# Quantised feed-forward stage and rotary cross-attention of a two-layer decoder: work moved between VectorE, ScalarE and GpSimd, and its order changed

## The edit

In the third attention VectorE divides the attention output by its row sums (`o_n`) before it sums the squares, no longer after; the rest of the split of the context (`c_low`) and the addition of the two rotary products go to GpSimd.

In the feed-forward's first block VectorE keeps the statistics; the reciprocal root is taken by GpSimd for four sequences at once, and with it an offset `-mean * rstd`; the norm itself is a ScalarE activation; the maxima are taken of four sequences at a time, and the order of norms and weights on each engine is a new one. In the second block the clip goes to GpSimd, which first zeroes the 64 unused partitions of the last hidden chunk, and VectorE takes the maximum of three chunks at once. In the third block ScalarE scales the last two of six chunks. Loops of the first and second block's VectorE and of the third block's ScalarE are unrolled, and the stores count on one semaphore.

```diff
 # third attention, VectorE (the sums of squares moved behind this)
                     dve.tensor_tensor(o_n[:].rearrange("p (h d) -> p h d", d=HD), o_rows[:, :, 0:HD],
 ...
+                if live(PR) and late:
+                    dve.wait_ge(squared, b + 1)
+                    dve.tensor_reduce(sum_sq[:], squares[:]..., op=ALU.add).then_inc(summed, 1)
+                    dve.tensor_tensor(mean_sq[:], sum_sq[:], k.rms_eps[:], ALU.add).then_inc(rms_eps, 1)
-                if live(XN) and split and late:
-                    dve.wait_ge(c_high_done, b + 1)
-                    dve.tensor_tensor(c_low..., c_t..., c_high..., ALU.subtract).then_inc(c_low_done, 1)
-                        dve.tensor_tensor(by_cos[:], by_cos[:], by_sin[:], ALU.add).then_inc(turned, 1)
 # third attention, GpSimd
+                if live(XN) and split and late:
+                    pool.wait_ge(c_high_done, b + 1)
+                    pool.tensor_tensor(c_low..., c_t..., c_high..., ALU.subtract).then_inc(c_low_done, 1)
                 if live(PR) and rotated:
 ...
                     last.then_inc(sin_done, 1)
+                    if late:
+                        pool.wait_ge(cos_done, b + 1)
+                        pool.tensor_tensor(by_cos[:], by_cos[:], by_sin[:], ALU.add).then_inc(turned, 1)
 # feed-forward, first block, GpSimd: for each unit u of 4 sequences
+                    pool.tensor_tensor(var_eps[:, at], mean_var[:, at, 1], eps, ALU.add)
+                    pool.tensor_tensor(rstd[:, at], var_eps[:, at], k.minus_half[:, 0:U], ALU.pow)
+                    pool.tensor_tensor(offset[:, at], mean_var[:, at, 0], rstd[:, at], ALU.mult)
+                    pool.tensor_scalar(offset[:, at], offset[:, at], -1.0, None, ALU.mult)
 # first block, ScalarE
+                        act.activation(xn_all[:, b // U, b % U * D:(b % U + 1) * D], x[:, b, :],
+                                       ACT.Identity, bias=offset[:, b:b + 1], scale=rstd[:, b:b + 1]
+                                       ).then_inc(xn_done, 1)
+                norms(0, B // 2)
 ...                                   # scales the three weights
+                norms(B // 2, 3 * B // 4)
 ...                                   # integers of the three weights
+                norms(3 * B // 4, B)
 # first block, VectorE
-                        dve.tensor_scalar(seq(flat, b), seq(x, b), mean, rstd, ALU.subtract, ALU.mult)
-                        dve.tensor_reduce(dst, seq(flat, b), axis=AX.X, op=ALU.max, ...)
+                statistics(0, B // 2)
 ...                                   # maxima of the three weights
+                statistics(B // 2, 3 * B // 4)
+                clip(0, "gate")
+                clip(1, "up")
+                statistics(3 * B // 4, B)
+                clip(2, "down")
+                for u in range(UNITS):
+                    dve.wait_ge(xn_done, U * u + U)
+                    dve.tensor_reduce(seq_max[:, U * u:U * u + U],
+                                      xn_all[:, u, :].rearrange("p (s d) -> p s d", d=D), axis=AX.X,
+                                      op=ALU.max, apply_absolute_value=True).then_inc(xn_maxed, 1)
 # second block, GpSimd
+                pool.memset(hidden[rows(IC - 1):P, :, (IC - 1) * UT:IC * UT], 0.0).then_inc(zeroed, 1)
+                for u in range(UNITS):
+                    pool.wait_ge(scaled, u + 1)
+                    pool.tensor_scalar(xn_all[:, u, :], xn_all[:, u, :], ROUND - QMAX - 1.0,
+                                       ROUND + QMAX, ALU.max, ALU.min).then_inc(clipped, 1)
 # second block, VectorE
-                        dve.tensor_scalar(unit(xn_all, u), ...).then_inc(clipped, 1)
-                                dve.tensor_reduce(*former, axis=AX.X, op=ALU.max, ...)   # each chunk
+                    dve.tensor_reduce(hidden_max[:, 2 * u + half:2 * u + half + 1],
+                                      hidden[:, u, 3 * half * UT:(3 * half + 3) * UT], axis=AX.X,
+                                      op=ALU.max, apply_absolute_value=True).then_inc(hidden_maxed, 1)
+                        if i == 3:
+                            peak(u, 0)
+                    peak(u, 1)
 # third block, VectorE
-                        for r, lo, hi in parts:      # all six chunks
+                        h = hidden_part(t, P, 0, (IC - 2) * UT)
+                        dve.tensor_scalar(h, h, act_inverse[:, 1:2], ROUND, ALU.mult, ALU.add)
 # third block, ScalarE, one unit ahead of its conversion to integers
+                    for i in (IC - 2, IC - 1):
+                        act.activation(h, h, ACT.Copy, bias=ROUND, scale=act_inverse[0:rows(i), 1:2]
+                                       ).then_inc(h_rest_scaled, 1)
```

More of the change, by code:

```diff
@@ L591, in body @@
                                       ALU.add).then_inc(qk_done, 1)
[L592 to L599, removed]
                 if live(PV):
@@ L608, in body @@
                                       ).then_inc(o_n_done, 1)
+                if live(PR) and late:
+                    b = t - PR
+                    dve.wait_ge(squared, b + 1)
+                    waits(dve, rms_done, b)
+                    dve.tensor_reduce(sum_sq[:], squares[:].rearrange("p (h d) -> p h d", d=HD),
+                                      axis=AX.X, op=ALU.add).then_inc(summed, 1)
+                    dve.wait_ge(summed, b + 1)
+                    dve.tensor_tensor(mean_sq[:], sum_sq[:], k.rms_eps[:], ALU.add).then_inc(rms_eps, 1)
                 if not rotated:
@@ L621, in body @@
                                       ALU.subtract).then_inc(xn_low_done, 1)
-                if live(XN) and split and late:
-                    b = t - XN
-                    dve.wait_ge(c_high_done, b + 1)
[L625 to L629, removed]
                 if live(PV) and turn_by_dve:
@@ L634, in body @@
                     dve.tensor_copy(o_t[:].rearrange("p c t -> p (c t)"), o_tp).then_inc(o_t_done, 1)
-                if live(PR) and rotated:
+                if live(PR) and rotated and not late:
                     b = t - PR
@@ L638, in body @@
                     dve.wait_ge(cos_done, b + 1)
[L639 to L642, removed]
-                        dve.tensor_tensor(by_cos[:], by_cos[:], by_sin[:], ALU.add).then_inc(turned, 1)
+                    waits(dve, qkt_p_done, b)
+                    dve.tensor_tensor(qk_rot[:], by_cos[:], by_sin[:], ALU.add).then_inc(rot_done, 1)
                 if late:
@@ L787, in body @@
                                        ).then_inc(x_biased, 1)
+                if live(XN) and split and late:
+                    b, xp = t - XN, (phase - XN) % 2
+                    pool.wait_ge(c_high_done, b + 1)
+                    waits(pool, v_p_done, b - 1)
+                    pool.tensor_tensor(c_low[:, xp, :, :].rearrange("p c t -> p (c t)"),
+                                       c_t[:, xp, :, :].rearrange("p c t -> p (c t)"),
+                                       c_high[:, xp, :, :].rearrange("p c t -> p (c t)").bitcast(F32),
+                                       ALU.subtract).then_inc(c_low_done, 1)
                 if live(PR) and rotated:
@@ L800, in body @@
                     last.then_inc(sin_done, 1)
+                    if late:
+                        pool.wait_ge(sin_done, b + 1)
+                        pool.wait_ge(cos_done, b + 1)
+                        pool.tensor_tensor(by_cos[:], by_cos[:], by_sin[:], ALU.add).then_inc(turned, 1)
                 if live(SC) and by_position:
@@ L1477, in quantised_ffn @@
         with ExitStack() as part:
-            norm = Norm(part, nc, name, sem)
+            stats = sb("stats", [P, 2, 6], F32, part)
+            mean_var = sb("mean_var", [P, B, 2], F32, part)
+            var_eps = sb("var_eps", [P, B], F32, part)
+            rstd = sb("rstd", [P, B], F32, part)
+            offset = sb("offset", [P, B], F32, part)
             names = ("gate", "up", "down")
@@ L1490, in quantised_ffn @@
             (tails, chain, sig_exp, inverted, w_scaled, clipped_w, ints_done, turned, copied,
-             diag_done, row_done, xn_done, xn_maxed, x_maxed, x_turned, x_taken, x_spread) = map(
+             diag_done, row_done, mean_done, eps_added, rstd_done, scaled_mean, offset_done, xn_done,
+             xn_maxed, x_maxed, x_turned, x_taken, x_spread) = map(
                  sem, ("tails", "chain", "sig_exp", "inverted", "w_scaled", "clipped_w",
-                       "ints_done", "turned", "copied", "diag_done", "row_done", "xn_done",
+                       "ints_done", "turned", "copied", "diag_done", "row_done", "mean_done",
+                       "eps_added", "rstd_done", "scaled_mean", "offset_done", "xn_done",
                        "xn_maxed", "x_maxed", "x_turned", "x_taken", "x_spread"))
-            before = 9
-            halves = ((0, before), (before, B - before))
             last_rows = rows(IC - 1)
@@ L1535, in _, with norms @@
                 pool.wait_ge(tails, 2)
```

(101 more changed lines are left out.)

## The computation

```python
# layer 1 cross-attention (h = layernorm(x), c = context)
q, (k, v) = h @ Wq, split(c @ Wkv)              # 16 heads of 16
q, k = rope(rms_norm(q, q_w), pos), rope(rms_norm(k, k_w), pos)
x = x + (softmax(q k^T / 4) v) @ Wo

# layer 1 feed-forward
def act_quant(x, clip):                          # ONE scale for the whole tensor
    s = sigmoid(clip) * max(abs(x)) / 127
    return clip_(round(x / s), -128, 127) * s
xq   = act_quant(layernorm(x), clip_x)
gate = xq @ wq(w_gate).T ; up = xq @ wq(w_up).T  # wq: one scale for each row, 704 rows
h    = act_quant(silu(gate) * up, clip_down)
x    = x + h @ wq(w_down).T
```

## Baseline

| what | value |
|---|---|
| time, median of 3 runs (lowest, highest) | 1440.68 us (1438.05, 1443.99) |
| the profiled execution, its own time | 1437.35 us |
| its span | 1435.6 us |
| busy, whole span: TensorE, VectorE, ScalarE, GpSimd | 1192.8, 1133.6, 700.0, 553.2 us |
| stretch 900 to 1165 us (third attention): the same four | 228.05, 218.59, 171.91, 76.91 us, granted clock 0.97 |
| stretch 1226 to 1340 us: the same four | 47.20, 87.35, 55.75, 27.31 us, granted clock 0.70 |
| stretch 1340 to 1436 us: the same four | 60.87, 80.60, 44.33, 36.37 us, granted clock 0.83 |
| feed-forward: first block, second block, third block begin at | 1244.2, 1299.3, 1376.7 us |
| GpSimd, third attention: product by sines, 128x256 | 725 ns |
| GpSimd, third block: addition, 128x256 | 1160 ns mean (0.80 us each in the last four) |
| GpSimd, first block: memset of 64x256 | 0.31 us |
| ScalarE, second block: Copy with scale, 128x1024 | 1142 ns |
| VectorE, third attention: c_low 128x256, addition 128x512 | 0.42, 0.68 us |

### Its profile

The page is one execution under the profiler, slowest core; times in us unless marked ns, Lnnn a source line. Parts: engine busy times, 40 slices in busy tenths (PEclk is TensorE's granted clock), DMA queues, the critical chain, the costliest instruction groups (busy, mean ns, idle before and its releaser), DMA issues. The chain is left out here.

```text
span 1435.6 us, 43933 instructions
## 1 busy us (share of the span) xinstructions
PE 1192.8 (83%) x15329; PEld 937.9 (65%) x15334; DVE 1133.6 (79%) x2980; ACT 700.0 (49%) x1700; POOL 553.2 (39%) x1003
## 2 busy tenths in 40 slices
PE   2899999997996769689999999589999999415756
PEld 2677777775885757577777777477777777312323
DVE  4788888855997985568888888578888888596987
ACT  0455555552442122145555555367666776246733
POOL 3677777754226751232222212133232322240027
PEclk9999999997998559899999999799999999857978
DMA  8998000000110116300000000000000000100003
GB/s 276 374 343 291 0 0 0 2 2 27 45 40 23 63 71 191 100 22 14 15 15 15 15 8 3 16 16 16 11 15 15 15 15 6 62 0 1 1 15 103
DMA packets 80784, 81.07 MB, mean 56 GB/s; under 512 B 5617, under 2 KB 77041, under 8 KB 80369
## 3 DMA queue, kind: packets, MB, share of 16 engines
q1 hardware_dynamic: 70704, 65.75, 14.1%
q0 software_dynamic: 3072, 8.39, 1.8%
q10 hardware_dynamic: 6912, 5.71, 1.2%
HBM read 31.87 MB, written 47.97 MB: 56 GB/s over the span
## 5 line engine op out<-in xcount | busy, mean ns | idle before, releaser
L498 DVE TENSOR_REDUCE l0a_neg_max<-l0a_scores 128x4 f32<-128x512 f32 x128 | 79.5, 684 | 21.5 <-PE l0a_scores L371 21.4
L806 POOL TENSOR_SCALAR_AFFINE_SELECT l0a_probs_t<-l0a_probs_t 128x512 f32<-128x512 f32 x128 | 95.4, 745 | 0.0
L498 DVE TENSOR_REDUCE l1x_neg_max<-l1x_scores 128x4 f32<-128x512 f32 x128 | 82.2, 685 | 15.8 <-PE l1x_scores L359 15.8
L797 POOL TENSOR_TENSOR l0a_by_sin<-l0a_qk,tables 128x256 f32<-128x256 f32 x64 | 57.2, 916 | 77.0 <-DVE l0a_qk L590 77.0
L498 DVE TENSOR_REDUCE l1a_neg_max<-l1a_scores 128x4 f32<-128x512 f32 x128 | 79.3, 683 | 6.3 <-PE l1a_scores L371 6.3
L797 POOL TENSOR_TENSOR l1x_by_sin<-l1x_qk,l_rope 128x256 f32<-128x256 f32 x64 | 45.1, 725 | 101.5 <-ACT l1x_qk L716 101.5
L513 DVE TENSOR_TENSOR l1a_probs_t<-l1a_probs_t,tables 128x512 f32<-128x512 f32 x128 | 82.3, 685 | 0.9 <-ACT l1a_probs_t L675 0.9
L675 ACT ACTIVATE l0a_probs_t<-l0a_scores 128x512 f32<-128x512 f32 x128 | 69.8, 614 | 21.7 <-PE l0a_scores L399 21.7
L135 POOL TENSOR_TENSOR l1a_var_eps<-l1a_mean_var,eps 128x1 f32<-128x1 f32 x32 | 6.1, 191 | 190.1 <-DVE l1a_mean_var L129 190.0
L675 ACT ACTIVATE l1a_probs_t<-l1a_scores 128x512 f32<-128x512 f32 x128 | 66.1, 603 | 21.8 <-PE l1a_scores L399 21.8
L1857 POOL TENSOR_TENSOR x_all<-x_all,l1f_addend 128x256 f32<-128x256 f32 (+1 forms) x32 | 36.4, 1160 | 100.9 <-DVE l1f_addend L1821 100.4
(11 more groups left out here) (398 smaller groups left out, 3964.3 us busy)
## 6 DMA issues: line engine op xcount, KB each, us to landing
rows_in<-zeros SPq DMA_DIRECT2D x16, 2048.0 KB, 17.4
l0f_xn<-rows_in SPq DMA_DIRECT2D x39, 128.0 KB, 2.3
rows_out<-l0f_y ACTq DMA_DIRECT2D x39, 128.0 KB, 2.0
l0x_c_t<-in_ctx_t SPq DMA_DIRECT2D x32, 128.0 KB, 2.1
l1x_c_t<-in_ctx_t SPq DMA_DIRECT2D x32, 128.0 KB, 2.1
out<-x_all SPq DMA_DIRECT2D x8, 512.0 KB, 2.9
x_all<-in_x SPq DMA_DIRECT2D x1, 3584.0 KB, 13.0
L_experts_sb<-in_L_experts SPq DMA_DIRECT2D x1, 2048.0 KB, 10.9
```

Source lines behind the costliest of these rows:

```text
L498: dve.tensor_reduce(neg_max[:, g, :], score_banks[g][:].rearrange("p (j s) -> p j s", j=4), axis=AX.X, op=ALU.max, negate=True).then_inc(m ...
L797: last = pool.tensor_tensor(dst[:, :, :, f, :], src[:, :, :, 1 - f, :], sin[:, :, f, :][:, :, None, :].broadcast_to([P, 2, H, HD // 2]), A ...
L806: pool.affine_select(probs_t[:, g, :, :], probs_t[:, g, :, :], [[0, 4], [1, S]], ALU.is_ge, 0.0, base=0, channel_multiplier=-1).then_inc(z ...
```

## Forecast, written ahead of the run

The attention was taken as bound by TensorE's wait for o_n, then ScalarE's exponentials; the feed-forward's first two blocks by VectorE. Gains of 19 + 13 - 1 + 4 = 35 us gave 1406 us, range 1393 to 1423.

## Timing with the edit

The kernel now needs 2.4% less time.

| kernel | median, us | lowest to highest, runs |
|---|---|---|
| before | 1439.37 | 1436.06 to 1443.99, 4 |
| after | 1404.72 | 1404.42 to 1406.93, 4 |

The ratio of after to before is 0.976, with a 95% interval of 0.9732 to 0.9788: the kernel is faster by 34.65 us. The profiled execution of after took 1406.93 us (span 1405.2), that of before 1437.35 us (span 1435.6). These two differ by 30.4 us of span, 4 us less than the medians do; the stages are compared within them.

A forecast was written before the change was run, and what follows sets the result against it.

The forecast's parts named there:

- The four terms: Gains predicted for the third attention (19 us) and the feed-forward's first (13), second (-1) and third (4) blocks, 35 us in all.
- The attention, predicted 19 us: Third attention: TensorE's wait for o_n goes, ScalarE's exponentials cap the gain at 0.71 us; 0.62 taken over 31 rounds.
- GpSimd's share: Third attention: GpSimd, busy 77 of 265 us, takes on some 2.2 us a round, at 725 ns for 256 columns.
- The feared way to a slower kernel: Third attention: late c_low on GpSimd and slower GpSimd work cost 1.7 us a round, giving 1456 us; slower had chance 0.04.
- The first block, predicted 13 us: Feed-forward's first block: VectorE is the chain; the 12.9 us norm leaves it, maxima shrink, waits for single reciprocal roots end.
- The predicted 9 us for the maxima: Feed-forward's first block: VectorE's maxima shrink from 13.0 us to an estimated 9.
- The second block, predicted -1 us: Feed-forward's second block: 4 us saved in rounds, but GpSimd's memset delays the first clip and the last joint maximum is longer.
- The steady rounds: Feed-forward's second block: VectorE is full at 8.1 us a round; joint maxima and the moved clip save some 0.5 us each.
- The third block, predicted 4 us: Feed-forward's third block: VectorE's 18.8 us of scaling falls by a third; the chain of conversion, product and addend stays.

## Afterwards

### Why the prediction was right, and where sizes were off

**The main cause.** Predicted were 1406 us, measured 1404.72: the kernel became 34.65 us faster (from 1439.37 us). By the two profiles about 19 us of that come from the third attention and about 14 from the feed-forward's first block. In the attention it is the order on VectorE. With the divided output `o_n` put ahead of the sum of squares, and nothing else changed, the kernel took 1422.6 us beside 1442.8 on the same chip, and the attention 308.1 us instead of 326.1. With the attention's whole change and the old feed-forward it took 1420.7 us and 307.3. With only the two operations moved to GpSimd it took 1430.9 us and 319.8, and TensorE waited its 0.65 us a round for `o_n` as before.

**The total is closer than its terms.** The four terms, predicted 19, 13, -1 and 4 us, sum to 35, and the medians gave 34.65. In the two profiles the same stages gained 18.6, 13.9, -2.2 and 0.9 us, 31.2 in all. The two large terms were sized well; that the total met the medians within half a microsecond is partly luck.

**The attention, predicted 19 us, measured 18.6.** The prediction read a round as TensorE waiting 0.64 us for `o_n`, and as capped by the exponentials that must end before the next scores, which would allow 0.71 us. It counted on 0.62 us a round; the round fell from 9.43 to 8.78 us, and TensorE's wait is now for the exponentials, 0.25 us a round. The prediction named the reorder and the moved work in one breath. The runs part them: by the attention's length the order alone gains 17.9 us, the moves alone 6.3, both 18.8; by the medians of the kernel it is 20.2, 11.9 and 22.1. Once the order is right, moving `c_low` and the addition adds 0.9 or 1.9 us, no more than runs of one kernel differ among themselves.

**GpSimd's share, predicted 2.2 us more a round, measured 2.0** (0.72 and 1.27 us). The feared way to a slower kernel, that `c_low` comes too late, did not come about: it ends at 1003.40, and TensorE begins to load it at 1003.97, so some 0.6 us were to spare. (The 1456 us given for that way do not follow from its own terms: a loss of 34 us in the attention less the 16 us of the other stages gives 1459.) What did happen is a hold: the norm on VectorE, 0.41 us before, takes 1.32 us in each round, and ends 0.16 us behind the rotary addition that runs on GpSimd (1007.52 to 1008.79). It costs nothing, since VectorE then waits for scores all the same, 0.41 us as in before.

**The first block, predicted 13 us, measured 13.9.** The reason given, that VectorE is the chain there and the norm leaves it, fits: VectorE's busy time fell by 13.2 us (48.99 to 35.80), ScalarE's rose from 14.65 to 30.90 beside it. The predicted 9 us for the maxima were 9.10. But the comparison with 13.0 us of before was misleading: those are lengths that overlap their neighbours. With maxima of one sequence in the new place, all 32 take 10.54 us from start to end, and the block grows by only 0.5 us, so the joining is a side matter. The rest is the norm's 12.9 us of VectorE, the waits for single reciprocal roots (1.6 us in all in before), and the new order and unrolled loops. None of these was tried by itself; that the norm is the largest is argued from these rows.

**The second block, predicted -1 us, measured -2.2.** The term that was mis-sized is the start. The prediction priced the memset (an estimated 4 us; from 0.31 us for 256 columns it would be 5.0; measured 3.51) but not GpSimd's clips, which take 3.62 us each where VectorE's took 0.69; the first product came 5.2 us later than before. With the first two clips given back to VectorE it came 2.1 us later than before, the block took 76.2 us instead of 79.5 and the kernel 1401.9 us. So the two clips are 3.1 us of the 5.2, and 2.1 are left with the memset still in front. The steady rounds were sized well: predicted 0.5 us shorter, measured 8.10 us (the fifth products of two units in before, at 1331.32 and 1339.42) to 7.39 or 7.45. Of that 0.55 us are the clip (a round is 7.99 us with all clips on VectorE), which leaves about 0.1 us for the joint maxima and the unrolled loop together.

**The third block, predicted 4 us, measured 0.9** in the two profiled executions. VectorE's scaling fell from 18.8 to 10.8 us, more than the third that was counted; what was mis-sized is how much of it the block would show. Over more profiles the gain is larger, and the block's length goes with TensorE's granted clock, a share of full speed:

| third block | length in us, granted clock, in four profiles each | mean |
|---|---|---|
| as before | 59.0 at 0.76, 59.3 at 0.73, 61.0 at 0.70, 60.9 at 0.70 | 60.0 |
| new | 58.0 at 0.71, 57.3 at 0.74, 56.7 at 0.74, 57.6 at 0.71 | 57.4 |

The mean gain is 2.6 us, and at like clocks 2 to 3 us. In the two profiles compared first, TensorE was granted less in after and was busy 39.15 us instead of 36.14 with the same 192 products. That the lower clock took the rest is argued from these rows, and was not tried.

### What to carry to other kernels

Ask first which wait on the engine that sets the round ends last, and what stands ahead of its producer in the producer's queue. Here an exchange of two neighbouring pieces of work gave nearly all of the attention's gain (17.9 of 18.8 us of its length), 1.1 us a round of work less on the same engine gave 6.3, and both together gave no more than the next cap allowed. When a part is measured alone, compare the stage and the medians: here they gave the moves a third and over a half of the order's gain. An operation that pays on a slower engine in steady rounds may cost at the start of a block, where nothing hides its latency. And a fast VectorE operation placed beside a long GpSimd one may last as long as that one does.

### What the runs showed of the hardware

GpSimd's price hangs on the operation: 1.27 us for an addition of two tensors of 128x512, 3.62 us for a clip of 128x1024 with two constants (maximum, then minimum), 3.51 us for a memset of 64x4096. By the column that is 2.5, 3.5 and 0.86 ns; VectorE's clip took 0.69 us, 0.67 ns a column. I had expected a clip of one tensor to cost less a column than an addition of two.

A tensor-with-constants operation on VectorE was held while GpSimd worked, in two places. The norm's 0.41 us became 1.32 beside the addition; with the order alone changed, and no addition on GpSimd, it stayed at 0.41. Two clips of 0.69 us became 3.45 beside a memset that only writes. The other way round, GpSimd's addition of 128x256 in the third block takes 0.72 us alone, and 1.70 us where VectorE has begun to scale just before it:

```profile
1359.51 1.28 DVE L1817 TENSOR_SCALAR l1f_hidden<-l1f_hidden,l1f_act_inverse 128x2048 f32<-128x2048 f32 x1
1359.67 1.70 POOL L1880 TENSOR_TENSOR x_all<-x_all,l1f_addend 128x256 f32<-128x256 f32 x1 [0.78 <-DVE l1f_addend L1832]
```

The Trainium skill, SBUF — State Buffer, section "Who interferes with whom", says that the two engines share a port pair, and that with VectorE in a mode that uses two ports, whichever of the two instructions issues first has the pair for its whole length, the other being fully blocked. By that rule, the traces agree in the main: the first clip ended some 0.6 us behind the memset (by the start of the conversion that waits for it), about the 0.69 us it takes alone. The norm ended only 0.16 us behind the addition, less than its own 0.41, so that it was held for the addition's whole length is not shown.
